# Scores in two pairs of PSUM banks with 1024-key passes, relative keys in the ring of the transposes

### What is the reference?

```python
# attention: 16 heads of 64, with relative keys and values
qkv = layernorm(x) @ w_attn
rel = jnp.tril(idx[:, None] - idx[None, :])
rk = embk[rel]
rv = embv[rel]
att = jnp.einsum('bhtd,bhsd->bhts', q, k) * scale + jnp.einsum('bhtd,tsd->bhts', q, rk)
att = softmax(where(causal, att, -inf))
y = jnp.einsum('bhts,bhsd->bhtd', att, v) + jnp.einsum('bhts,tsd->bhtd', att, rv)
x = x + y @ w_proj
# then a top-1 mixture of 8 experts (1024 -> 2048 -> 1024, relu), with its own residual
```

### What does the change do?

The four banks of 512 become two pairs of 1024. A score chunk has up to 1024 keys: PE writes it with up to two matmuls, and VectorE takes it in one pass. A step has two chunks at most, where it had four. Where a chunk begins more than 384 keys ahead of the oldest key with a relative term of its own, the second operand of the pass is two runs of 512, one of zeros at the start of rel_sb and one near the step's relative keys. The relative keys (still up to 512 at a time) take turns with the transposed groups in the two banks of ps_t. The exponential of step n-1 stands behind the second chunks of step n in the list, where it stood behind the first. The output projection fills one pair, and VectorE adds it in one pass of 1024. In the first stage the projections keep the four halves.

```diff
@@ -26,6 +26,8 @@
 NK = 1152
 WR = 1280
 PAD = 384
+ZW = 128
+RELW = ZW + 6 * (PAD + NK)
 NSLOT = 8
 R_AHEAD = 10
 Y_LAG = 8
...
@@ -63,8 +65,12 @@
     return max(0, (i - 8) * 128)
 
 
-def chunks(n):
-    return [(c, min(c + 512, n)) for c in range(0, n, 512)]
+def chunks(n, width=512):
+    return [(c, min(c + width, n)) for c in range(0, n, width)]
+
+
+def key_chunks(v):
+    return chunks((v // 16 + 1) * 128, 1024)
 
 
 def projection_order():
...
@@ -103,17 +109,17 @@
     order += [("rw", u, 0) for u in range(R_AHEAD // 2)] + [("rd", 0, 0), ("rd", 1, 0)]
     made = []
     for n in range(NV + Y_LAG + 20):
-        keys = range(len(chunks((n // 16 + 1) * 128)) if n < NV else 0)
+        keys = range(len(key_chunks(n)) if n < NV else 0)
         ahead = range(len(chunks(distances((n + R_AHEAD) // 16))) if n + R_AHEAD < NV else 0)
         groups = [(n - 2, g) for g in range((n - 2) // 128 + 1 if 0 <= n - 2 < NV else 0)]
         if 0 <= n - Y_LAG < NV:
             groups.append((n - Y_LAG, FAR))
-        for c in range(4):
+        for c in range(3):
             if c in keys:
                 order.append(("qk", n, c))
             if c in ahead:
                 order.append(("r", n + R_AHEAD, c))
-            if c == 0 and 0 <= n - 1 < NV:
+            if c == 1 and 0 <= n - 1 < NV:
                 order.append(("exp", n - 1, 0))
             if c < len(groups):
                 order.append(("t", groups[c], 0))
...
@@ -200,29 +206,33 @@
     stage1 = projection_order()
     stage2 = attention_order()
     banks = Ring(2)
-    rbanks = Ring(2)
+    vbanks = Ring(2)
+    pairs = Ring(2)
     tbanks = Ring(2)
     grp_no = {}
-    for kind, a, b in stage1 + stage2:
-        if kind in ("k", "qk"):
+    for kind, a, b in stage1:
+        if kind == "k":
             banks.take((kind, a, b))
-        elif kind in ("q", "v", "r"):
-            rbanks.take((kind, a, b))
+        elif kind in ("q", "v"):
+            vbanks.take((kind, a, b))
         elif kind == "xtr":
             tbanks.take((kind, a))
+    for kind, a, b in stage2:
+        if kind == "qk":
+            pairs.take((kind, a, b))
+        elif kind == "r":
+            tbanks.take((kind, a, b))
         elif kind == "t":
             tbanks.take((kind, a))
             grp_no[a] = len(grp_no)
         elif kind in ("yt", "xt"):
             tbanks.take((kind, a))
-        elif kind == "proj":
-            for dc in range(2):
-                banks.take((kind, a, dc))
-        elif kind in ("lg", "rk"):
-            banks.take((kind, a))
+        elif kind in ("proj", "lg", "rk"):
+            pairs.take((kind, a))
 
     bank_of = {key: (k, use) for key, (k, use) in banks.at.items()}
-    bank_of.update({key: (2 + k, use) for key, (k, use) in rbanks.at.items()})
+    bank_of.update({key: (2 + k, use) for key, (k, use) in vbanks.at.items()})
+    bank_of.update({key: (4 + k, use) for key, (k, use) in pairs.at.items()})
 
     with ExitStack() as gctx:
         E = gctx.enter_context
...
@@ -335,14 +345,14 @@
                 zero_sb = B(nc.sbuf_tensor("zero_sb", [128, WR // 2], BF16))
                 btab_sb = B(nc.sbuf_tensor("btab_sb", [40, C], BF16))
                 bt32_sb = B(nc.sbuf_tensor("bt32_sb", [40, C], F32))
-            rel_sb = A(nc.sbuf_tensor("rel_sb", [128, 6 * (PAD + NK)], BF16))
+            rel_sb = A(nc.sbuf_tensor("rel_sb", [128, RELW], BF16))
             prv_sb = A(nc.sbuf_tensor("prv_sb", [128, 4 * ND], BF16))
             p_sb = A(nc.sbuf_tensor("p_sb", [128, 2 * 2 * T], BF16))
             pd_sb = A(nc.sbuf_tensor("pd_sb", [128, 6 * ND], BF16))
             s_sb = A(nc.sbuf_tensor("s_sb", [128, 2 * T], F32))
             wproj_sb = A(nc.sbuf_tensor("wproj_sb", [128, 8 * C], BF16))
             yT_sb = A(nc.sbuf_tensor("yT_sb", [128, C], BF16))
-            ps_s = [A(nc.psum_tensor(f"ps_s{k}", [128, 512], F32)) for k in range(4)]
+            ps_w = [A(nc.psum_tensor(f"ps_w{k}", [128, 1024], F32)) for k in range(2)]
             ps_t = [A(nc.psum_tensor(f"ps_t{k}", [128, 1024], BF16)) for k in range(2)]
             ps_y = [A(nc.psum_tensor(f"ps_y{k}", [128, 512], F32)) for k in range(2)]
 
...
@@ -371,6 +381,7 @@
             widx_sb = A(nc.sbuf_tensor("widx_sb", [128, NB], U32))
 
         steps = [NB - 1 - n // 2 if n % 2 else n // 2 for n in range(NB)]
+        ps_s = [ps_w[k // 2][:, k % 2 * 512:(k % 2 + 1) * 512] for k in range(4)] + [ps_w[k][:] for k in range(2)]
         last_group = max(grp_no, key=grp_no.get)
         N_MS = 11
         N_NEG = NSLOT * 2 * 16
...
@@ -533,6 +541,13 @@
             k, use = tbanks.at[key]
             eng.wait_ge(s_tfull[k], use + 1)
             return k
+
+        def tbank_done(eng, key):
+
+            k, use = tbanks.at[key]
+            eng.wait_ge(s_tfree[k], use + 1)
+
+        ps_r = [ps_t[k][:].bitcast(F32) for k in range(2)]
 
         def first_stage_over(eng):
 
...
@@ -657,8 +671,8 @@
                     elif u >= 4 and u % 2 == 0 and b == 0:
                         act.wait_ge(s_rw[(u // 2 - 2) % 4], count(u // 2 - 2, 4))
                     a, e = chunks(distances(u // 16))[b]
-                    k = bank_ready(act, ("r", u, b))
-                    act.copy(prv(u, a, e), ps_s[k][:, 0:e - a]).then_inc(s_free[k], 1)
+                    k = tbank_ready(act, ("r", u, b))
+                    act.copy(prv(u, a, e), ps_r[k][:, 0:e - a]).then_inc(s_tfree[k], 1)
                 elif kind == "exp":
                     i = u // 16
                     last = len(key_chunks(u)) - 1
...
@@ -765,13 +779,14 @@
                         dve.wait_ge(s_tab, 3)
 
                     dve.tensor_tensor(v_sb[:, o:o + 512].rearrange("p (h d) -> p h d", d=64),
-                                      ps_s[k][:].rearrange("p (h d) -> p h d", d=64), ev_last, ALU.add).then_inc(s_free[k], 1)
+                                      ps_s[k].rearrange("p (h d) -> p h d", d=64), ev_last, ALU.add).then_inc(s_free[k], 1)
 
             n_ysd = 0
             rt = 0
 
             first_stage_over(dve)
-            dve.memset(AP(rel_sb[:].tensor, 0, [[6 * (PAD + NK), 128], [PAD + NK, 6], [1, PAD]]), 0.0).then_inc(s_tab, 1)
+            dve.memset(AP(rel_sb[:].tensor, ZW, [[RELW, 128], [PAD + NK, 6], [1, PAD]]), 0.0).then_inc(s_tab, 1)
+            dve.memset(rel_sb[:, 0:ZW], 0.0).then_inc(s_tab, 1)
             for kind, u, b in stage2:
                 if kind == "qk":
                     i = u // 16
...
@@ -782,17 +797,18 @@
                         if u >= 2:
                             dve.wait_ge(s_exp, u - 1)
                         else:
-                            dve.wait_ge(s_tab, 4)
+                            dve.wait_ge(s_tab, 5)
                     else:
                         bank_done(dve, ("qk", u, b - 1))
                     k = bank_ready(dve, ("qk", u, b))
-                    if e <= lo:
-                        zero = rel(u, -1, 0)
-                        bias = AP(zero.tensor, zero.offset, [zero.ap[0], [0, e - a]])
+                    out, scores = s_sb[:, u % 2 * T + a:u % 2 * T + e], ps_s[k][:, 0:e - a]
+                    if lo - a > PAD:
+                        near = rel(u, a + 512 - lo, a + 512 - lo + 1)
+                        bias = AP(near.tensor, 0, [near.ap[0], [near.offset, 2], [1, 512]])
+                        out, scores = [t.rearrange("p (n c) -> p n c", n=2) for t in (out, scores)]
                     else:
                         bias = rel(u, a - lo, e - lo)
-                    dve.tensor_tensor_reduce(s_sb[:, u % 2 * T + a:u % 2 * T + e], ps_s[k][:, 0:e - a], bias, -1.0,
-                                             3.0e38 if b == 0 else neg_max(u, b - 1), ALU.add, ALU.min,
+                    dve.tensor_tensor_reduce(out, scores, bias, -1.0, 3.0e38 if b == 0 else neg_max(u, b - 1), ALU.add, ALU.min,
                                              neg_max(u, b)).then_inc(s_free[k], 1)
                 elif kind == "t" and not by_scalar(u):
                     copy_group(dve, dve.tensor_copy, u)
...
@@ -810,12 +826,9 @@
                 elif kind == "proj":
                     x = xt_sb[:]
                     dve.wait_ge(s_xq[u % 2], 16 * (u // 2 + 1))
-                    for dc in range(2):
-                        k = bank_ready(dve, ("proj", u, dc))
-                        dve.tensor_tensor(x[:, dc * 512:(dc + 1) * 512], ps_s[k][:], x[:, dc * 512:(dc + 1) * 512],
-                                          ALU.add).then_inc(s_free[k], 1)
-                    bank_done(dve, ("proj", u, 0))
-                    bank_done(dve, ("proj", u, 1))
+                    k = bank_ready(dve, ("proj", u))
+                    dve.tensor_tensor(x, ps_s[k], x, ALU.add).then_inc(s_free[k], 1)
+                    bank_done(dve, ("proj", u))
                     norm_stats(NT + u, x)
                 elif kind == "norm":
                     o = (u % 2) * 32
...
@@ -1047,17 +1060,18 @@
             for kind, u, b in stage2:
```

(47 more changed lines are left out.)

### What did one profiled run look like?

The page is one execution under the profiler, slowest core; times in us unless marked ns, Lnnn a source line. Parts: engine busy times, 40 slices in busy tenths (PEclk is TensorE's granted clock), DMA queues, the critical chain, the costliest instruction groups (busy, mean ns, idle before and its releaser), DMA issues.

```text
span 1862.4 us, 42079 instructions; the slowest of 8 cores (1778.9 to 1862.4 us)
## 1 busy us (share of the span) xinstructions
PE 1425.8 (77%) x13397; PEld 910.7 (49%) x13397; DVE 865.0 (46%) x2266; ACT 838.9 (45%) x1540; POOL 305.3 (16%) x357
## 2 busy tenths in 40 slices
PE   0899957777777758787777776729888898888677
PEld 0444434554555535555555555517555555555443
DVE  3332134677777757787787878730111111111111
ACT  1333245777777656787676766502112111112110
POOL 6000010000000010000000001034343333333211
PEclk9999957899999978999999998959899877799889
DMA  9311076789999897999777768679648512799991
GB/s 185 88 55 48 4 140 183 228 283 290 302 331 312 273 244 236 282 286 286 234 254 236 257 207 228 185 144 182 119 79 162 108 49 61 133 182 173 188 203 69
DMA packets 190899, 349.64 MB, mean 188 GB/s; under 512 B 41852, under 2 KB 91020, under 8 KB 183522
## 3 DMA queue, kind: packets, MB, share of 16 engines
q1 hardware_dynamic: 154178, 245.03, 42.3%
q0 software_dynamic: 36512, 101.93, 29.5%
HBM read 419.13 MB, written 139.05 MB: 300 GB/s over the span
## 4 chain that ended last, share of the span: by engine, by line
PE 56%; issue 14%; DMA 12%; DVE 7%; ACT 7%; another core or an unknown queue 2%; POOL 1%; SPq 1%; DVEq 1%; ACTq 0%; POOLq 0%
PE ps_s L1156 14%; PE ps_t L1014 8%; PE ps_s L1038 6%; PE ps_t L1176 6%; PE ps_y L1176 6%; DMA bm<-p_sb 4%; PE ps_s L1100 4%; PE ps_s L1060 3%; PE ps_s L1033 3%; DMA rs<-prv_sb 3%; PE ps_y L1086 3%; ACT p_sb L672 2%; DVE s_sb L794 2%; PE ps_s L1053 2%; ACT pt_sb L710 2%
## 5 line engine op out<-in xcount | busy, mean ns | idle before, releaser
L661 ACT CAST prv_sb<-ps_s 128x512 bf16<-128x512 f32 (+3 forms) x448 | 241.5, 542 | 234.8 <-PE ps_s L1053 180.8
L672 ACT ACTIVATE p_sb<-s_sb,mx_sb 128x128 bf16<-128x128 f32 (+15 forms) x256 | 309.6, 1209 | 45.8 <-DVE mx_sb L794 22.7
L700 ACT ACTIVATE hT_sb<-ps_s,b1s_sb 128x256 bf16<-128x256 f32 x240 | 98.7, 472 | 492.8 <-PE ps_s L1156 344.3
L1156 PE MATMUL ps_s<-xb_sb,w_sb 128*128 128x256 bf16 x1792 | 253.6, 299 | 71.5 <-issue 28.6
L710 DVE COPY pt_sb<-ps_t 128x1024 bf16<-128x1024 bf16 (+7 forms) x480 | 262.9, 549 | 73.3 <-PE ps_t L1014 46.1
L1060 PE MATMUL ps_s<-k_sb,qz_sb 128*128 128x512 bf16 (+3 forms) x640 | 229.1, 360 | 87.7 <-DVE mx_sb L794 75.3
L794 DVE CUSTOM_DVE_ANT_0 s_sb<-ps_s,rel_sb,mx_sb 128x512 f32<-128x512 f32 (+3 forms) x384 | 247.6, 645 | 22.1 <-DVE mx_sb L794 15.8
L1156 PEld LDWEIGHTS ps_s<-xb_sb,w_sb 128*128 128x128 bf16 x1792 | 189.3, 107 | 120.6 <-issue 85.3
L1014 PE MATMUL ps_t<-eye_sb,p_sb 128*128 128x128 bf16 x2176 | 193.0, 225 | 52.8 <-ACT p_sb L672 36.0
L1014 PEld LDWEIGHTS ps_t<-eye_sb,p_sb 128*128 128x128 bf16 x2176 | 146.5, 100 | 155.8 <-issue 123.4
L948 DVE SCALAR_TENSOR_TENSOR xg_sb<-ps_t,gate_sb,xg_sb 128x512 f32<-128x512 f32 x30 | 22.5, 751 | 405.2 <-PE ps_t L1178 290.2
(11 more groups left out here) (147 smaller groups left out, 1544.3 us busy)
## 6 DMA issues: line engine op xcount, KB each, us to landing
rs<-prv_sb SPq DMA_DIRECT2D x72, 512.0 KB, 4.9
pd_sb<-bm SPq DMA_DIRECT2D x72, 512.0 KB, 6.3
rel_sb<-rs SPq DMA_DIRECT2D x64, 576.0 KB, 6.8
bm<-p_sb SPq DMA_DIRECT2D x64, 576.0 KB, 5.1
xt_sb<-x SPq DMA_DIRECT2D x32, 512.0 KB, 5.9
w_sb<-w POOLq DMA_DIRECT2D x12, 1024.0 KB, 17.7
x_spill<-xt_sb SPq DMA_DIRECT2D x16, 512.0 KB, 5.0
wqkv_sb<-w_attn POOLq DMA_DIRECT2D x24, 256.0 KB, 20.8
```

What stands on the lines that cost most here:

```text
L661: act.copy(prv(u, a, e), ps_s[k][:, 0:e - a]).then_inc(s_free[k], 1)
L672: act.activation(pw(u, 0, n), s_sb[:, u % 2 * T:u % 2 * T + n], AF.Exp, bias=neg_max(u, last), scale=-1.0, accum_out=sums(u)).then_inc(s_e ...
L700: act.activation(hT(n, m), ps_s[m // 2 % 4][:, m % 2 * 256:m % 2 * 256 + 256], AF.Relu, bias=b1s(n, m, m + 1)).then_inc(s_relu, 1)
L1156: ins = pe.matmul(ps_s[m // 2 % 4][:, m % 2 * 256:m % 2 * 256 + 256], w1(q, kk, kk + 1)[:, m * 128:(m + 1) * 128], xb(n)[:, kk * 256:(kk + ...
```

### How long did it take before?

| | |
|---|---|
| time, median of 3 runs | 1850.11 us (1849.19 to 1870.06) |
| profiled execution: time, span | 1864.19 us, 1862.4 us |
| spans of the 8 cores | 1778.9 to 1862.4 us |
| busy over the span: PE, DVE, ACT, POOL | 77%, 46%, 45%, 16% |
| relative-key evictions, L661 | x448, 241.5 us, idle before them 234.8 us |
| read of the running maximum after each VectorE pass, 300 to 1280 us | x609, 83 ns mean |
| proj's adds on VectorE, L815, 300 to 1280 us | 30 of 128x512, 692 ns mean |
| read of the sum after each exponential, 300 to 1280 us | x227, 196 ns mean |

### Did it help?

Run time went up by 6.4%.

The change made the kernel slower: 1979.47 us (median of 4 runs, 1967.33 to 2006.0) against 1854.76 us for the kernel before, ratio 1.064 with a 95% interval of 1.058 to 1.071. The prediction had 1842 us with a range up to 1890. The spans of the cores went from 1779-1862 us to 1906-1966 us, so all cores are slower. In some executions of every kernel here the cores of one die show a lower granted clock and the time is some per cent longer; ratios are taken without these, medians and ranges of times include them.

What follows compares the result with a forecast made beforehand. It took VectorE to bind late in attention and DRAM trips between 400 and 600 us. Savings of 16 + 5 - 9 = 12 us, less 4 us for jitter, gave 1842 us, 80% between 1795 and 1890 us.

Steps and rivals of the forecast that it cites:

- tiles with busy DMA engines were counted at nothing: Between 400 and 600 us, DMA share 0.95: trips through DRAM bind, so a shorter VectorE pass buys little.
- loop and step are equal, and I count 0: Tiles near 800 us, steps of 4.3 us with DMA nearly full, and the two behind them: 0 us saved.
- one loop only, that of the exponential: Late steps: exponential, transposed group, relative-key matmul behind it, second eviction, next exponential; 5.0 us on average.
- The gain late in attention: Last two tiles: each of 32 steps saves 0.5 us from 5.5 us, 16 us in all.
- The 4.7 us of VectorE work: Between 1100 and 1150 us: VectorE works about 4.7 us of each 5.5 us step, falling to 4.1 us.
- The sum: Whole kernel: 16 us late steps plus 5 us score-matmul waits minus 9 us unsplit projection add, 12 us saved.
- The 1.7 us of PE work and handovers: In the late exponential loop: estimated remainder beside exponential 2.0, read 0.2, eviction 0.59 and, in half the steps, copy 1.0 us.
- VectorE's saving: Last twelve tiles: 256 passes fewer at about 0.3 us each, 75 us of VectorE; the time gets less.
- The range: Whole kernel: 80% between 1795 and 1890 us; chances 0.25 faster by over 2%, 0.60 within 2%, 0.15 slower by over 2%.
- a loop on the slow side: From tile 4 on: the exponential loop sets 192 steps at 0.4 us more, 77 us, 1927 us; no chance of its own.

### Why was the prediction wrong?

**The main cause.** The kernel became 6.4% slower because the relative keys were put into the two PSUM banks of the transposed groups. With that part alone in the kernel before, the time rose by 7.4% (interval 6.4% to 8.5%). With the two other parts kept (passes of 1024 and the later exponential) and the relative keys made in the score pairs instead, ahead of a step's transposed groups, the kernel was 1.3% above the kernel before (0.2% to 2.3%, from two executions). In the shared ring PE's transposes waited 222 us for copies of groups, against 80 us before.

**How it costs.** The order of the list gives the banks in turn, and in tiles 4 to 7, where relative keys and groups alternate, every group falls into the bank of the group before: its transposes start 0.14 us after that copy ends, and the copy can stand behind an exponential of 0.94 us. The kernel before with all groups in one bank, and nothing shared, lost 13.3%. The changed kernel with only the order of the relative keys altered, so that from tile 4 on groups alternate between the banks, lost 3.4% in place of 6.4%. So in the changed kernel these turns are about half of the loss. In the kernel before with the shared ring alone the same order gained less, from 7.4% to about 6% in two executions, though the waits for copies fell from 205 to 48 us there; why is open. The other half goes with the sharing, but how is not shown. In the reordered kernel transposes waited 73 us for evictions and relative keys 56 us for copies, yet all waits of PE came to 228 us against 213 us on the same core before, and its busy time to 715 us against 670 us. The Trainium skill, Perfetto Trace Analysis, section Matmuls, says that independent matmul groups should rotate through different PSUM banks so that the evacuation of one overlaps the matmuls of the next. The trace agrees, with 13.3% where they did not rotate at all; a ring of two that is shared with another kind of work looks like rotation in the code and was none in the trace.

**The step that failed: tiles with busy DMA engines were counted at nothing.** The prediction said that between 400 and 600 us the trips through DRAM bind, at a DMA share of 0.95, and gave tiles 4 to 7 no term at all. For the tiles near 800 us, with DMA nearly full, and the two behind them it said that "loop and step are equal, and I count 0". Against the saving it priced one loop only, that of the exponential, and the wait of a transposed group for the copy of the group before it was put at nothing. Measured, that wait is 222 us in place of 80 us, tiles 4 to 7 lost 52 us and tiles 8 to 11 lost 24 us, and the DMA share between 400 and 600 us fell to 0.77. Before, tiles 4 to 7 took 3.1 us a step (200 us for 64 steps). In the changed kernel the step from 504.03 to 507.19 us, with a wait for a copy at each of its groups, took 3.2 us, and the mean of these tiles was 3.9 us. So the DMA share of 0.95 was no cover under which a slower loop of PE and the copies came free.

**The gain late in attention did not come either.** The prediction had the last two tiles at 5.0 us a step in place of 5.5 us, 16 us saved. By the busy time of the exponential they took 167 us before and 171 us in the changed kernel, 5.2 and 5.3 us for each of 32 steps. The 4.7 us of VectorE work that the prediction put into such a step are not what its row gives: 122.83 of 150 us at 5.5 us a step is 4.5 us. The sum did not depend on it, as it took the loop of 5.0 us as the limit. The 1.7 us of PE work and handovers in that loop was an estimate without a row of its own.

**The loop was the wrong one.** The prediction saw that PE could no longer run ahead, and then followed the exponential to the second eviction. That place of the exponential, alone in the kernel before, changed nothing that can be measured (ratio 0.997, 0.992 to 1.001), and in the changed kernel it helps: with the exponential back in its old place the ratio was 1.090. The loop is real, though. With the relative keys in the score pairs and made behind the group that waits for the exponential, both evictions stood ahead of the next exponential: the loop ran at 3.8 us a step and the kernel lost 11.7%. Making them ahead of that group, one entry of the list moved, cut that to 1.3%.

**VectorE's saving was over-sized, and bought no time.** I reckoned 0.3 us for each pass less, 75 us in all, from the durations of pass and read. The records overlap on the engine. In the kernel before (VectorE's timeline, late in attention; the first pass of a step has no running maximum among its inputs, the later ones have):

```profile
1105.30 0.69 DVE L794 CUSTOM_DVE_ANT_0 s_sb<-ps_s,rel_sb 128x512 f32<-128x512 f32 x1
1105.91 0.09 DVE L794 DVE_READ_ACCUMULATOR2_ANT mx_sb<- 128x1 f32 x1
...
1107.19 0.74 DVE L794 CUSTOM_DVE_ANT_0 s_sb<-ps_s,rel_sb,mx_sb 128x512 f32<-128x512 f32 x1
1107.86 0.08 DVE L794 DVE_READ_ACCUMULATOR2_ANT mx_sb<- 128x1 f32 x1
1107.86 0.62 DVE L710 COPY pt_sb<-ps_t 128x896 bf16<-128x896 bf16 x1
```

A first pass of 512 is followed 0.61 us after its start (1105.30 to 1105.91) and a later one 0.67 us after (1107.19 to 1107.86). The read holds the engine not at all when a copy follows, as the copy starts in the same moment. Where the step's next pass follows at once, it stands idle for 0.21 us more until the maximum is there (at 1103.49 and 1109.36 us), but such waits are 16 us in all in the attention stage. In the changed kernel:

```profile
1203.56 1.23 DVE L811 CUSTOM_DVE_ANT_1 s_sb<-ps_w,rel_sb 128x1024 f32<-128x1024 f32 x1
1204.71 0.08 DVE L811 DVE_READ_ACCUMULATOR2_ANT mx_sb<- 128x1 f32 x1
```

Here it is 1.15 us for a first pass of 1024, which takes the place of a first and a later pass of 512. So a pass less saves 0.61 + 0.67 - 1.15 = 0.13 us by these records, 33 us over 254 passes, and VectorE's busy time over the whole span fell by 26 us (865.0 to 839.4). None of it was seen in the time. With the transposes' ring free, long passes and late exponential together gave 1.013; the late exponential with passes of 512 gave 0.997. In the shared ring with the early exponential the long passes had 1.090 (1.080 to 1.099) and the short ones 1.074 (1.064 to 1.085). No run had the long passes alone. The Trainium skill, Perfetto Trace Analysis, section Optimizing Scalar/DVE Operations, says that larger operations can improve throughput if the engine is saturated. VectorE was the busiest compute engine late in attention, at 122.83 of 150 us, and not saturated, and no run shows a gain from the larger passes.

**The range.** The prediction named a loop on the slow side that sets all 192 steps from tile 4 on at 0.4 us more, 77 us, at 1927 us, and kept it out of its range. Tiles 4 to 15 lost 91 us, 0.5 us a step. That the sizes are near is luck: the loop that was named is that of the exponential and the second eviction, and its place in the list cost nothing. The cost came from the turns of the banks and the waits for copies.

### What carries over to other kernels?

When two kinds of work are put into one ring of banks, write down which bank each use gets over a few steps of the list, and look for uses of one kind that land where their predecessor was: a ring of two then works as a ring of one. Price every loop through such a ring (producer, bank, copy, and all that stands ahead of the copy on its engine), not only the one that looks longest, and do not take a stage to be safe because its DMA is nearly full. Where a matmul or an eviction stands in the list can be worth more than its length: one entry moved took 9% off the time of one kernel here.

### What did the runs show of the hardware?

The record that reads VectorE's accumulator (83 ns) costs nothing when a copy follows, which starts in the same moment, and a record of 0.74 us is followed 0.67 us after its start by the next operation. The sum of the records overstates what the engine would gain from fewer passes, here 75 us by records against 33 us by starts. A pass of 1024 over two banks of PSUM, with its second operand in two runs of 512, took as long (1223 ns) as one with a plain operand, which has 83 records of the same mean: the ones with two runs are named ANT_1.

```profile
L811 DVE CUSTOM_DVE_ANT_1 s_sb<-ps_w,rel_sb 128x1024 f32<-128x1024 f32 x61 | 74.6, 1223 | 21.9 <-ACT p_sb L686 13.7 <-PE ps_w L1073 5.5 <-remote 1.6
```
